# Graph attention on eight cores: turned exponentials by blocks of queries, one spill a group, and eleven groups that spill

## The edit

`pT` is laid out as (pair, block of 32 queries, key tile, query in the block) and no longer as (pair, key tile, query). A copy from PSUM now writes runs of 32 elements, and the weighing reads its 128 queries as four runs of 32. In return VectorE's blocks have the order of `turned`: the spill is one transfer of 128 rows of 4 KB in place of four in runs of 32 elements, and each of the four fills reads runs of 256 elements (1 KB). `SPILLING` grows from nine groups to eleven: 0 and 5 go by VectorE and DMA too, their eight TensorE transposes and two copies are gone, and their spills and fills stand between the stacking transfers on SyncE's queue.

```diff
--- before.py
+++ after.py
@@ -49,7 +49,7 @@
 LAST_UNITS = UNITS - GROUP_UNITS
 
 SPILLED = 1
-SPILLING = (1, 2, 3, 4, 6, 7, 8, 9, 10)
+SPILLING = tuple(range(GROUPS - 1))
 DVE_HALVES = ((1, 0), (2, 1), (4, 0), (4, 1), (5, 0), (7, 1))
 BLOCKED = GROUPS - 2
 BATCHES = ((0, NG), (NG, 2 * NG), (2 * NG, 3 * NG), (3 * NG, BLOCKED))
@@ -186,9 +186,9 @@
         q_stage = xb[:].rearrange("p t d -> p (t d)").rearrange("p (c s n) -> p c s n", s=2, c=KC)
         with ExitStack() as units:
             prob = [sb(f"prob{i}", [P, N], units) for i in range(P_SLOTS)]
-            pT = [sb(f"pT{i}", [P, PAIR, NT, P], units) for i in range(T_SLOTS)]
-
-        turned = nc.dram_tensor("turned", (HD, GH * NT, P), fp32, kind="Internal").ap()
+            pT = [sb(f"pT{i}", [P, PAIR, GH, NT, HD], units) for i in range(T_SLOTS)]
+
+        turned = nc.dram_tensor("turned", (P, GH, NT * HD), fp32, kind="Internal").ap()
         sums = nc.dram_tensor("sums", (GH, HD, GH, NG, PAIR), fp32, kind="Internal").ap()
 
         def stage(s, c, part):
@@ -340,22 +340,20 @@
                 sp.wait_ge(blocks_done, spills(n) + 1)
                 if spills(n) > 0:
                     sp.wait_ge(fill_ld, DMA * GH * spills(n))
-                for b in range(GH):
-                    sp.dma_start(turned[:, :, HD * b:HD * (b + 1)],
-                                 blocks[HD * b:HD * (b + 1), :].rearrange("i (a j) -> i a j", j=HD)).then_inc(spill_st, DMA)
+                sp.dma_start(turned, blocks[:].rearrange("p (c f) -> p c f", c=GH)).then_inc(spill_st, DMA)
 
             def fill_turned(n):
 
                 slot, s = turned_to(GROUP_UNITS * n + SPILLED)
-                sp.wait_ge(spill_st, DMA * GH * (spills(n) + 1))
+                sp.wait_ge(spill_st, DMA * (spills(n) + 1))
                 if n < 2:
                     for j in range(GH):
                         sp.wait_ge(st_k[0][j], STACKED)
                 else:
                     sp.wait_ge(pv_done, n - 1)
                 for c in range(GH):
-                    sp.dma_start(pT[slot][HD * c:HD * (c + 1), s].rearrange("i k n -> i (k n)"),
-                                 turned[:, NT * c:NT * (c + 1), :].rearrange("i k n -> i (k n)")).then_inc(fill_ld, DMA)
+                    sp.dma_start(pT[slot][HD * c:HD * (c + 1), s].rearrange("i b k j -> i b (k j)"),
+                                 turned.rearrange("(b i) c f -> c i b f", i=HD)[c]).then_inc(fill_ld, DMA)
 
             def spill_and_fill(n):
                 spill_blocks(n)
@@ -363,8 +361,10 @@
 
             sp.wait_ge(kq_lo, BLOCK_ORDER.index((K1, KC - 1)) + 1)
             stack_k(KC - 1, 0)
+            spill_blocks(0)
             stack_k(KC - 1, 1)
             stack_k(KC - 1, 2)
+            fill_turned(0)
             stack_k(KC - 1, 3)
 
             def stack_q1(j):
@@ -403,6 +403,10 @@
                 if j == 0:
                     sp.wait_ge(late_lo, KC)
                 stack_q1(j)
+                if j == 1:
+                    spill_blocks(5)
+                if j == 2:
+                    fill_turned(5)
             spill_and_fill(6)
             write_sums(1)
             read_sums(1)
@@ -623,8 +627,8 @@
                     for j in range(GH):
                         act.wait_ge(st_k[{0: 0, 5: 1, 13: 2}[u]][j], STACKED)
                 slot, s = turned_to(u)
-                nc.scalar.copy(pT[slot][:, s, TPH * half:TPH * (half + 1)],
-                               ps_t[TURN[u, half] % T_BANKS][:, 0].rearrange("p (k n) -> p k n", k=TPH)
+                nc.scalar.copy(pT[slot][:, s, :, TPH * half:TPH * (half + 1)].rearrange("p b k j -> p k b j"),
+                               ps_t[TURN[u, half] % T_BANKS][:, 0].rearrange("p (k b j) -> p k b j", k=TPH, b=GH)
                                ).then_inc(moved_by_act, 1)
 
             def move_last_o(s):
@@ -650,7 +654,8 @@
             exponentials(3)
             exponentials(4)
             stage_full(EARLY_BLOCKS + 1)
-            move(SPILLED, 1)
+            if 0 not in SPILLING:
+                move(SPILLED, 1)
             move(2, 0)
             move(3, 0)
             for n in range(GROUPS):
@@ -813,7 +818,7 @@
             def turn_probs(u):
                 dve.wait_ge(exp_done, u + 1)
                 if spills(u // GROUP_UNITS) > 0:
-                    dve.wait_ge(spill_st, DMA * GH * spills(u // GROUP_UNITS))
+                    dve.wait_ge(spill_st, DMA * spills(u // GROUP_UNITS))
                 nc.vector.transpose(blocks[:].rearrange("p (c k j) -> p c k j", c=GH, k=NT),
                                     prob[u % P_SLOTS][:].rearrange("p (k c i) -> p c k i", c=GH, i=HD)).then_inc(blocks_done, 1)
 
@@ -826,8 +831,8 @@
                     for j in range(GH):
                         dve.wait_ge(st_k[1 if u == 4 else 2][j], STACKED)
                 slot, s = turned_to(u)
-                nc.vector.tensor_copy(pT[slot][:, s, TPH * half:TPH * (half + 1)],
-                                      ps_t[TURN[u, half] % T_BANKS][:, 0].rearrange("p (k n) -> p k n", k=TPH)
+                nc.vector.tensor_copy(pT[slot][:, s, :, TPH * half:TPH * (half + 1)].rearrange("p b k j -> p k b j"),
+                                      ps_t[TURN[u, half] % T_BANKS][:, 0].rearrange("p (k b j) -> p k b j", k=TPH, b=GH)
                                       ).then_inc(moved_by_dve, 1)
 
             def invert_sums(i):
@@ -1049,7 +1054,7 @@
                     for j in range(GH):
                         h = GH * g + j
                         last = nc.tensor.matmul(weighed(n)[HD * j:HD * (j + 1), :], v[:, k, HD * h:HD * (h + 1)],
-                                                pT[(GH * n + j) % T_SLOTS][:, :, k], start=(k == 0), stop=(k == NT - 1))
+                                                pT[(GH * n + j) % T_SLOTS][:, :, :, k], start=(k == 0), stop=(k == NT - 1))
                 if half == 1:
                     last.then_inc(pv_done, 1)
 
@@ -1061,7 +1066,7 @@
                     for j in range(GH):
                         h = H - GH + j
                         last = nc.tensor.matmul(ps_s[HD * j:HD * (j + 1), s, 0:P], v[:, k, HD * h:HD * (h + 1)],
-                                                pT[turned_to(LAST_UNITS + j)[0]][:, s, k], start=(k == 0), stop=(k == NT - 1))
+                                                pT[turned_to(LAST_UNITS + j)[0]][:, s, :, k], start=(k == 0), stop=(k == NT - 1))
                 last.then_inc(last_pv_done, 1)
 
             def turn_last_output(s):
```

## What the kernel has to compute

```python
h = maximum(layernorm(x), 0)
q, k, v = heads(h @ Wq + bq), heads(h @ Wk + bk), heads(h @ Wv + bv)
scores = einsum('bhqd,bhkd->bhqk', q, k) / sqrt(32) + beta * adj
scores = where(adj > 0, scores, -9e15)
out = x + merge(einsum('bhqk,bhkd->bhqd', softmax(scores), v))
```

## The kernel as it stood

| what | before |
|---|---|
| median of 3 runs (lowest to highest) | 231.13 us (230.58 to 231.77) |
| the profiled execution's own time | 232.14 us |
| its span, slowest core (all cores) | 229.9 us (225.2 to 229.9) |
| mean granted TensorE clock, slowest core (lowest) / highest | 0.991 / 1.000 |
| busy: PE, VectorE, ScalarE, GpSimd | 97%, 86%, 79%, 63% |
| SyncE's and GpSimd's DMA (q1) | 53,036 packets, 21.85 MB |
| DMA packets under 512 B | 47,510 of 57,335 |
| chain that ended last: PE, DMA, SyncE's queue | 83%, 6%, 5% |

### Profiler output for the unedited kernel

The page is one execution under the profiler, slowest core; times in us unless marked ns, Lnnn a source line. Parts: engine busy times, 40 slices in busy tenths (PEclk is TensorE's granted clock), DMA queues, the critical chain, the costliest instruction groups (busy, mean ns, idle before and its releaser), DMA issues.

```text
span 229.9 us, 5505 instructions; the slowest of 8 cores (225.2 to 229.9 us)
## 1 busy us (share of the span) xinstructions
PE 222.2 (97%) x1976; PEld 177.6 (77%) x1976; DVE 197.2 (86%) x352; ACT 182.5 (79%) x333; POOL 144.4 (63%) x181
## 2 busy tenths in 40 slices
PE   7999999999999999999999999989999997999994
PEld 7987899988877778777787777867778775678783
DVE  2889973748999999999997999989999999499752
ACT  2357320589999999999998999989989999399870
POOL 2122799719999401395899769958997920585920
PEclk9999999999999999999999999999999999799999
DMA  5993599889436363651788739436366463562211
GB/s 134 256 327 85 113 248 251 220 222 242 128 46 133 61 106 94 151 121 36 161 206 208 160 99 153 96 73 116 94 108 146 67 107 84 79 135 44 68 26 50
DMA packets 57335, 30.21 MB, mean 131 GB/s; under 512 B 47510, under 2 KB 51100, under 8 KB 57308
## 3 DMA queue, kind: packets, MB, share of 16 engines
q1 hardware_dynamic: 53036, 21.85, 43.9%
q0 software_dynamic: 4272, 8.00, 14.6%
HBM read 14.07 MB, written 6.33 MB: 89 GB/s over the span
## 4 chain that ended last, share of the span: by engine, by line
PE 83%; DMA 6%; SPq 5%; ACT 2%; issue 1%; DVE 1%; POOL 0%; DVEq 0%; POOLq 0%; ACTq 0%
PE ps_t L1028 28%; PE ps_s L1008 17%; PE ps_o L1051 15%; PE ps_s L962 7%; DMA turned<-blocks 4%; SPq L344 3%; PE ps_s L922 3%; PE ps_t L991 3%; PE ps_o L991 3%; PE ps_o L962 3%; PE ps_s L1063 2%; DMA pT<-turned 1%; DMA sums<-rinv 1%; PE ps_s L974 1%; SPq L357 1%
## 5 line engine op out<-in xcount | busy, mean ns | idle before, releaser
L808 DVE CUSTOM_DVE_ANT_0 prob<-ps_s,mask 128x1024 f32<-128x1024 f32 x96 | 115.1, 1217 | 12.2 <-PE ps_s L1008 8.9
L614 ACT ACTIVATE prob<-prob,nmax 128x1024 f32<-128x1024 f32 x96 | 110.8, 1158 | 11.2 <-DVE nmax L808 11.2
L1028 PE MATMUL ps_t<-ident,prob 128*128 128x128 f32 x696 | 87.3, 273 | 0.0
L1028 PEld LDWEIGHTS ps_t<-ident,prob 128*128 128x128 f32 x696 | 79.5, 141 | 9.9 <-issue 0.6
L626 ACT COPY pT<-ps_t 128x512 f32<-128x512 f32 x111 | 62.2, 585 | 10.9 <-PE ps_t L1028 10.6
L1008 PE MATMUL ps_s<-ks,qs 96*128 96x512 f32 x192 | 62.9, 428 | 0.0
L1051 PE MATMUL ps_o<-pT,v 128*32 128x256 f32 x704 | 44.1, 392 | 2.7 <-ACT pT L626 1.7
L829 DVE COPY pT<-ps_t 128x512 f32<-128x512 f32 x63 | 42.9, 683 | 3.1 <-PE ps_t L1028 2.2
L1008 PEld LDWEIGHTS ps_s<-ks,qs 96*128 96x128 f32 x192 | 30.9, 190 | 11.7 <-issue 9.0
L1051 PEld LDWEIGHTS ps_o<-pT,v 128*32 128x32 f32 x704 | 21.9, 112 | 19.9 <-issue 9.3
L514 POOL TENSOR_SCALAR m_tmp<-mask 128x512 f32<-128x512 f32 x12 | 23.2, 1933 | 10.0 <-DMA mask<-in_adj 8.7
(11 more groups left out here) (76 smaller groups left out, 178.2 us busy)
## 6 DMA issues: line engine op xcount, KB each, us to landing
ks<-k_stage SPq DMA_DIRECT2D x36, 128.0 KB, 5.7
turned<-blocks SPq DMA_DIRECT2D x36, 128.0 KB, 3.5
pT<-turned SPq DMA_DIRECT2D x36, 128.0 KB, 3.0
mask<-in_adj POOLq DMA_DIRECT2D x6, 512.0 KB, 5.1
qs<-xb POOLq DMA_DIRECT2D x36, 64.0 KB, 4.0
qs<-xb SPq DMA_DIRECT2D x12, 192.0 KB, 4.0
out<-x_res POOLq DMA_DIRECT2D x40, 32.0 KB, 2.9
mask<-in_adj SPq DMA_DIRECT2D x2, 512.0 KB, 9.4
```

The lines of the kernel that those rows point to most:

```text
L614: nc.scalar.activation(p[:], p[:], ACT.Exp, bias=nmax[pair % 2][:, s, h:h + 1], scale=-1.0, accum_out=rsum[pair % 2][:, h % GH, h // GH, s ...
L808: nc.vector.tensor_tensor_reduce(out=prob[u % P_SLOTS][:], in0=ps_s[:, b:b + 2, :], in1=mask[t % (2 * PAIR)][:].rearrange("p (a n) -> p a ...
L1028: last = nc.tensor.transpose(ps_t[TURN[u, half] % T_BANKS][:, 0, P * k:P * (k + 1)], prob[u % P_SLOTS][:, cols], ident[:])
```

## Timing with the edit

Run time went down by 1.4%.

| | before | after |
|---|---|---|
| median of 4 runs (lowest to highest) | 231.34 us (230.58 to 231.77) | 228.16 us (227.80 to 228.26) |
| span of the slowest core (all cores) | 229.9 us (225.2 to 229.9) | 225.7 us (223.1 to 225.7) |
| DMA packets, of them under 512 B | 57,335, 47,510 | 26,085, 10,374 |

The ratio is 0.9863, with a 95% interval of 0.9833 to 0.9893: 3.2 us faster, where 4.2 were forecast.

A forecast was written before the change was run, and what follows sets the result against it. The prediction took TensorE to bound the steady groups, VectorE close behind. From 231.1 us it took 1.8 for transposes and 2.4 for late fills, giving 226.9 us, range 224.8 to 229.8.

The forecast's parts named there:

- group 0's part of one term: Start of the kernel: removing group 0's eight TensorE transposes saves 0.89 us, half of the 1.8 us for groups 0 and 5.
- The wait that was named ScalarE: Before a weighing at 194.74 us on one core: 1.70 us idle, named ScalarE but more likely group 9's late fill.
- should take most of that away: Late fills: one spill in 4 KB rows removes most of 3.3 us on the slowest core, counted as 2.4 us.
- The discount: Late fills: 2.4 us counted of the slowest core's 3.3 us, because other cores are already faster.
- Removing them saves 0.89 us: Group 5's weighing interval: without its eight extra TensorE transposes it falls from 8.39 to 7.50 us, saving 0.89 us.
- twice that, for groups 0 and 5, 1.8 us: Groups 0 and 5: taking both groups' transposes off TensorE saves twice group 5's 0.89 us, 1.8 us.
- The rival: VectorE's 63 copies: 32-element runs cost 0.1 us each, 6.3 us come back, 233 us; chance of slower 0.09.
- VectorE's two additional transposes of 1.24 us: Groups 0 and 5: VectorE gives up a 0.68 us copy, takes a 1.24 us transpose in each, which fits.

## Looking back

### Why the prediction was right, and where its terms were off

**The outcome.** The forecast was 226.9 us with a range of 224.8 to 229.8; the kernel took 228.16, down from 231.34. The side and the main cause were right; group 0's part of one term did not come on the core that sets the time.

**The main cause is the spill's long rows.** In the kernel before, TensorE stood now and then before a weighing of the values because the fill from DRAM had not landed. With the new layout and its single spill alone, still nine groups, the kernel fell from 234.87 to 228.77 us on one chip. With eleven groups alone and the old spill it rose to 241.15 us on that chip. With eleven groups and four spill transfers each, there too, 4 KB rows took 229.09 us (228.37 to 231.47) and 128-byte runs at least 237.30. The spill in four transfers of 128-byte runs kept the fills waiting 7.3 us (median of groups 6 to 10), in four transfers of 4 KB rows 4.9, in a single one of 4 KB rows 3.4. On the chip of the first comparison the slowest core's time from its first weighing to its last fell by 5.6 us, some 4.5 of them late fills and what followed them.

**Why the length of the runs matters.** Busy time with the spill in flight, first the kernel before on core 1, then the changed kernel on core 3; the last two columns are the share of the 16 DMA engines and GB/s.

```profile
137.00:145.00 8.00, 8.00 (x81) 6.00 (x74) 8.00 (x16) 7.70 (x14) 7.82 (x11) 1.00 0.83 128
```

```profile
137.60:141.00 3.40, 3.40 (x30) 2.80 (x23) 3.40 (x6) 3.11 (x7) 3.40 (x7) 1.00 0.83 237
```

The engines are busy for the same share, 0.83, and move 128 GB/s against 237, with other transfers in both stretches. The Trainium skill, page "DMA: Bandwidth & Descriptors", section "Why small descriptors are slow (HBM only)", puts the slowness of small descriptors down to a fixed overhead for each packet and each descriptor. The trace agrees in direction, 128 GB/s with the short runs against 237 at the same share; how much of the difference is that overhead, no run here separates.

**The wait that was named ScalarE was the fill.** The prediction took the 1.70 us before one weighing of the kernel before, put down to a ScalarE copy, for a late fill of group 9. That held: the fills had been issued from 188.19 to 189.88 us, the last of them, issued at 189.46, took 4.9 us to land, and the weighing began at 194.74, 0.4 us after the last had landed. In the changed kernel the ScalarE copies take 585 ns as before and the wait is gone. A wait for several semaphores is shown under the one that came last in the records.

**The step "should take most of that away", counted as 2.4 us for the late fills, was right in kind.** For the slowest core, late fills were worth some 4.5 us from first weighing to last: 1.78 by an interval of 9.47 us in place of 7.69, 1.64 by the weighing that then ran at a lower clock, the rest by smaller waits in groups 6 to 8. The discount, made because other cores were faster, was needed: the slowest core after is another one. Over all eight cores the even part fell by 2.7 us in the mean (from 150.4 to 147.6), 0.9 of it group 5's transposes.

**The step "Removing them saves 0.89 us", for group 5's transposes, was right.** The interval went from 8.39 to 7.51 us on every core that had no wait in it, 0.88 us. It came back as 8.38 in the run that left group 5 on TensorE.

**The step that failed is "twice that, for groups 0 and 5, 1.8 us".** Group 0 was priced by group 5's interval, as if TensorE alone bounded it too. In the mean of the cores its transposes were worth about that much: in two pairs of kernels, each pair on one chip and with group 0 on TensorE in one of the two, the first weighings started 0.8 us earlier without them (64.89 to 64.13 us, and 64.04 to 63.23; one profiled execution of each). But the latest core of a pair gained 0.1 and 0.7. The first weighing now also waits for group 0's fill, whose spill stands in the queue among the stacking of the keys, and on late cores that wait ended last. In the comparison that was forecast, the mean start moved by only 0.3 us (64.24 to 63.96), and the slowest core started at 65.61, 0.8 us later than the latest of before. There the fills were issued 59.47 - 50.41 = 9.1 us after the spill, the last landed at 65.3 us, and TensorE idled for 1.26 us until then; in the kernel before no core idled at this point. The slowest core sets the time, and on it group 0's 0.9 us did not come. With group 0 back on TensorE the kernel took 228.07 us, no slower than the changed kernel's 228.16 and 227.72 us in the two other comparisons. Without group 0's 0.9 us the sum would have been 231.1 - 0.9 - 2.4 = 227.8 us.

**The rival did not come.** A cost of 0.1 us for each VectorE copy that writes runs of 32 elements was the way to 233 us. The copies take 683 ns before and after, the matmuls that read such runs have a median of 379 ns in both. VectorE's two additional transposes of 1.24 us opened no gap in group 5: its intervals are those of every other group.

**What stays open.** How often a fill is late seems to depend on the chip: the kernel before took 231.3, 234.9 and 230.4 us in three comparisons, the last two on different chips, and the changed one 228.2 and 227.7 in the first and the third. Why group 0's spill and fills take longer on some cores than on others was not tried. Nor was why the interval at group 10 is 7.69 us in kernels that turn group 0 on TensorE and 7.51 in those that don't.

### What to carry to other kernels

A round trip through DRAM that is off the chain on most cores still sets the time of an eight-core program if it is late on one, so look at the spacing of the consumer on all cores before pricing it. Lay out the staging tile so that each partition writes one long row. Price a stage that you move away from TensorE by that stage's own bound: the same eight transposes were worth 0.88 us on every core in the middle of the kernel, but at its start, behind a crowded DMA queue, the slowest core lost them again to a fill that landed late.

### What was not expected of the hardware

- A single transfer of 4096 short runs whose slowest dimension is 4 took 15.1 us from its issue to that of the fills, against 7.3 us for the same runs in four transfers of 32 rows each, and the kernel went from 230.41 to 297.08 us.
- A late fill costs more than its wait. After 4.06 us of waiting the weighing took 3.64 us in place of 1.93, and after 1.70 us it took 3.49; in that stretch (185 to 200 us) the mean granted clock was 0.89, so part of it ran at 1.2 and not 2.4 GHz.
- Copies that write and matmuls that read 32-element runs in place of 128 cost nothing: 683 and 379 ns in both kernels.
- With fills in time the cores are alike within 0.1 us over 147.6 us; the late fills had spread them over 4.5 us.
